# A mixture-of-experts routing stage rearranged: two-part picks, TensorE tile prefix, gates gathered per tile

## The diff under test

The picks are made for tiles 0 to 11 and then for tiles 12 to 15, with the second pick from the logits and not from their exponentials. TensorE computes the running rank over the tiles by bfloat16 matmuls. The one-hot rows are made by ScalarE (Square, then ReLU) for some tiles and by VectorE for the others. The tables have three facts and not six; GpSimd makes none of them. The gates are transposed, stored to DRAM by a DMA that ScalarE issues, and gathered for each slot tile by a third indirect DMA. GpSimd's expert part is unrolled and reads its indices straight from the tables. The filler matmuls go from 28 to 20 before the tables and 24 behind them. The core of the diff:

```diff
-WARM = 28
+WARM = 20, 24
+CUT = 12
...
+    ohb = [OHBflat[:, 0:CUT * E], OHBflat[:, CUT * E:TILES * E]]
+    pe.wait_ge(s_bf16_made, 1)
     pe.wait_ge(s_picks, 1)
...
+    mm(psCount, ohb[0], ONESB, start=True, stop=True).then_inc(s_counted, 1)
...
+    mm(psRank[0], TRIB, ohb[0], start=True, stop=False)
+    pe.wait_ge(s_counts, 1)
+    mm(psRank[0], CNT[0:CUT * E, :], PASTB[0:CUT * E, 0:CUT * E], start=False, stop=True).then_inc(s_ranked, 1)
+    mm(psRank[1], CNT[0:CUT * E, :], PASTB[0:CUT * E, CUT * E:(TILES + 1) * E], start=True, stop=False)
+    pe.wait_ge(s_picks, 2)
+    mm(psRank[1][:, 0:(TILES - CUT) * E], TRIB, ohb[1], start=False, stop=False)
+    for t in range(CUT, TILES):
+        past = TILES - t
+        last = mm(psRank[1].rearrange("p (t e) -> p t e", e=E)[:, t + 1 - CUT:, :], ONESB,
+                  OHB[:, t, :].unsqueeze(1).to_broadcast([P, past, E]), start=False, stop=t == TILES - 1)
+    last.then_inc(s_ranked, 1)
+    def keep_warm(count):
+        for n in range(count):
+            last = mm(PS[6][:, 0:P], const(C_IDENT, P), const(C_IDENT, P), start=n == 0, stop=n == count - 1)
+        last.then_inc(s_warmed, 1)
+    keep_warm(WARM[0])
+    def tables(k, tiles):
+        for t in tiles:
+            n = (k, t)
+            last = mm(psTables, ROW1[:, k, t, :], TILE1[:, :, k, t, :], start=n == (0, CUT), stop=n == (1, 7))
+        return last
+    pe.wait_ge(s_tile_hot, 3)
+    pe.wait_ge(s_row_hot, 1)
+    tables(0, range(CUT, TILES))
+    pe.wait_ge(s_row_hot_act, 1)
+    tables(0, range(CUT))
+    pe.wait_ge(s_tile_hot, 6)
+    tables(1, range(CUT, TILES))
+    pe.wait_ge(s_row_hot, 2)
+    tables(1, range(8, CUT))
+    pe.wait_ge(s_row_hot_act, 2)
+    tables(1, range(8)).then_inc(s_tables_made, 1)
+    pe.wait_ge(s_gates_made, 1)
+    nc.tensor.transpose(psGates, GATE[:, :, :].rearrange("p k t -> p (k t)"), const(C_IDENT, P)).then_inc(s_gates_turned, 1)
+    keep_warm(WARM[1])
...
+    act.wait_ge(s_o_made, TILES)
+    for dst, src in ((TRIB, const(C_TRI, P)), (ONESB, const(C_ONES, P)), (PASTB, const(C_TILES_PAST, (TILES + 1) * E))):
+        last = nc.scalar.activation(dst, src, ACT.Copy)
+    last.then_inc(s_bf16_made, 1)
+    act.wait_ge(s_counted, 1)
+    nc.scalar.activation(CNT[0:CUT * E, :], psCount, ACT.Copy).then_inc(s_counts, 1)
+    act.wait_ge(s_logits_centred, 2)
+    nc.scalar.activation(R[:, 0, :, :], R[:, 2, :, :], ACT.Exp).then_inc(s_logits_exp, 1)
+    act.wait_ge(s_second_known, 2)
+    nc.scalar.activation(SM[:, 4, :], SM[:, 3, :], ACT.Exp).then_inc(s_logits_exp, 1)
+    def row_hot(n, k, tiles):
+        for t in tiles:
+            last = nc.scalar.activation(ROW1[:, k, t, :], const(C_ROWS_DOWN, P), ACT.Square, scale=-1.0, bias=NROW[:, k, t:t + 1])
+        last.then_inc(s_row_squared, 1)
+        act.wait_ge(s_row_squared, n)
+        part = ROW1[:, k, tiles.start:tiles.stop, :]
+        nc.scalar.activation(part, part, ACT.Relu, scale=-2.0, bias=const(C_ONES, 1)).then_inc(s_row_hot_act, 1)
+    act.wait_ge(s_rows_known, 1)
...
+    row_hot(1, 0, range(CUT))
+    row_hot(2, 1, range(8))
...
+    act.wait_ge(s_gates_turned, 1)
+    nc.scalar.activation(GATET, psGates, ACT.Copy).then_inc(s_gates_taken, 1)
+    act.wait_ge(s_gates_taken, 1)
+    act.dma_start(gates.rearrange("(r c) o -> r (c o)", c=P), GATET).then_inc(s_gates_out, 16)
...
-    for k in range(2):
-        pool.wait_ge(s_gate_parts, 1)
-        pool.wait_ge(s_tile_hot, k + 1)
-        for f in range(FACTS - POOL_FACTS, FACTS):
-            pool.tensor_tensor(TILE1[:, f, k], TILE1[:, 0, k], FACT[:, f - 1, k, :].unsqueeze(2).to_broadcast([P, TILES, SLOT_TILES]),
-                               ALU.mult).then_inc(s_pool_facts_hot, 1)
-    def gather(t, u):
+    def gather(t):
         free(pool, s_xg_turned, t - 1)
         pool.sem_inc(s_pool_waits, 1)
-        pool.tensor_copy(SIDX[:, 0, u:u + 1], TAKE[:, bass.ds(t, 1)]).then_inc(s_take_idx, 1)
-        pool.wait_ge(s_take_idx, t + 1)
+        pool.indirect_dma_start(XG[:, t % 2, :], None, xs,
+                                bass.IndirectOffsetOnAxis(ap=TAKE[:, t, 0:1], axis=0)).then_inc(s_xg_in[t % 2], 16)
+    def gather_gate(t):
+        free(pool, s_gate_in[t % 2], 16 * (t // 2))
         pool.sem_inc(s_pool_waits, 1)
...
-    def give(t, u):
-        pool.tensor_copy(SIDX[:, 1, u:u + 1], GIVE[:, bass.ds(t, 1)]).then_inc(s_give_idx, 1)
-        pool.wait_ge(s_give_idx, t + 1)
+        pool.indirect_dma_start(SG[:, t:t + 1], None, gates,
+                                bass.IndirectOffsetOnAxis(ap=TAKE[:, t, 1:2], axis=0)).then_inc(s_gate_in[t % 2], 16)
+    def give(t):
         pool.wait_ge(s_y_ready, t + 1)
         free(pool, s_y_added, 16 * t)
         pool.sem_inc(s_pool_waits, 1)
-        pool.indirect_dma_start(out_rows, bass.IndirectOffsetOnAxis(ap=SIDX[:, 1, u:u + 1], axis=0), Y[:, u, :],
+        pool.indirect_dma_start(out_rows, bass.IndirectOffsetOnAxis(ap=GIVE[:, t:t + 1], axis=0), Y[:, t % 2, :],
                                 None, bounds_check=B * NP - 1, oob_is_err=False,
                                 compute_op=ALU.add).then_inc(s_y_added, 16)
+    pool.wait_ge(s_take_known, 1)
+    pool.wait_ge(s_rows_out, 16 * (TILES // QT))
+    gather(0)
+    gather(1)
+    pool.wait_ge(s_residual_out, 16 * BPT)
     pool.wait_ge(s_tables_known, 1)
...
+    pool.wait_ge(s_gates_out, 16)
+    gather_gate(0)
+    gather_gate(1)
+    for t in range(SLOT_TILES + 1):
         if t + 2 < SLOT_TILES:
...
+            gather(t + 2)
+        if t >= 1:
+            give(t - 1)
+        if t + 2 < SLOT_TILES:
+            gather_gate(t + 2)
...
+    def pick_experts(part):
+        tiles = (slice(0, CUT), slice(CUT, TILES))[part]
+        n = tiles.stop - tiles.start
+        z, zc, u = (R[:, i, tiles, :] for i in (1, 2, 3))
...
+        down, down_valid = all_tiles(const(C_DOWN, E)), all_tiles(const(C_DOWN_VALID, E))
+        dve.wait_ge(s_logits_made, tiles.stop)
+        step(v.tensor_tensor(z, psL[part].rearrange("p (t e) -> p t e", e=E), each(SM[:, 8, tiles]), ALU.mult))
+        step(v.tensor_tensor(z, z, all_tiles(GB[:, :]), ALU.add))
+        step(v.tensor_reduce(best, z, AX.X, ALU.max))
+        v.tensor_tensor(zc, z, each(best), ALU.subtract).then_inc(s_logits_centred, 1)
+        dve.wait_ge(s_logits_centred, part + 1)
+        step(v.scalar_tensor_tensor(u, zc, 0.0, down_valid, ALU.is_ge, ALU.mult))
+        step(v.tensor_reduce(low, u, AX.X, ALU.max))
+        step(v.tensor_tensor(OHK[:, 0, tiles, :], down, each(low), ALU.is_equal))
+        step(v.scalar_tensor_tensor(z, OHK[:, 0, tiles, :], -1e30, zc, ALU.mult, ALU.add))
+        v.tensor_reduce(second, z, AX.X, ALU.max).then_inc(s_second_known, 1)
+        dve.wait_ge(s_second_known, part + 1)
+        step(v.tensor_tensor(z, z, each(second), ALU.subtract))
+        step(v.scalar_tensor_tensor(u, z, 0.0, down_valid, ALU.is_ge, ALU.mult))
+        step(v.tensor_reduce(low, u, AX.X, ALU.max))
+        step(v.tensor_tensor(OHK[:, 1, tiles, :], down, each(low), ALU.is_equal))
+        v.tensor_tensor(OHB[:, tiles, :], OHK[:, 0, tiles, :], OHK[:, 1, tiles, :], ALU.add).then_inc(s_picks, 1)
+    def read_ranks(part):
+        tiles = (slice(0, CUT), slice(CUT, TILES))[part]
+        n = tiles.stop - tiles.start
+        rank, rank_tile = RANK[:, :, tiles], RANKT[:, :, tiles]
+        dve.wait_ge(s_ranked, part + 1)
+        step(v.tensor_tensor(PROD[:, :, tiles, :], OHK[:, :, tiles, :],
+                             psRank[part][:, 0:n * E].rearrange("p (t e) -> p t e", e=E).unsqueeze(1).to_broadcast([P, 2, n, E]), ALU.mult))
+        step(v.tensor_reduce(rank, PROD[:, :, tiles, :], AX.X, ALU.add))
+        step(v.tensor_scalar(rank_tile, rank, 1.0 / P, -(P - 1) / (2 * P), ALU.mult, ALU.add))
+        step(v.tensor_scalar(rank_tile, rank_tile, MAGIC, -MAGIC, ALU.add, ALU.add))
+        v.scalar_tensor_tensor(NROW[:, :, tiles], rank_tile, float(P), rank, ALU.mult, ALU.subtract).then_inc(s_rows_known, 1)
+        dve.wait_ge(s_rows_known, part + 1)
...
+    pick_experts(0)
+    pick_experts(1)
+    read_ranks(0)
+    step(v.tensor_scalar(tiles_each[:, 0:E], psRank[1][:, (TILES - CUT) * E:], 1.0 / P, (P - 1) / P - (P - 1) / (2 * P), ALU.mult, ALU.add))
+    step(v.tensor_scalar(tiles_each[:, 0:E], tiles_each[:, 0:E], MAGIC, -MAGIC, ALU.add, ALU.add))
...
+    read_ranks(1)
+    dve.wait_ge(s_o_turned, TILES)
+    rest = slice(CUT, TILES)
+    v.tensor_tensor(ROW1[:, :, rest, :], NROW[:, :, rest].unsqueeze(3).to_broadcast([P, 2, TILES - CUT, P]),
+                    const(C_ROWS_DOWN, P).unsqueeze(1).unsqueeze(1).to_broadcast([P, 2, TILES - CUT, P]),
+                    ALU.is_equal).then_inc(s_row_hot, 1)
+    step(v.tensor_tensor(PROD, OHK, first_tile.unsqueeze(1).unsqueeze(1).to_broadcast([P, 2, TILES, E]), ALU.mult))
+    step(v.tensor_reduce(SLOTT[:, :, :], PROD, AX.X, ALU.add))
+    step(v.tensor_tensor(SLOTT[:, :, :], SLOTT[:, :, :], RANKT[:, :, :], ALU.add))
...
```

(158 more changed lines are left out.)

90 lines of the change are left out of this document (9 added, 81 removed).

## The program it belongs to

```python
def _L0_ffn_ref(x, gate_w, gate_b, w1, b1, w2, b2):
    D, H, O, E, TOPK = (256, 1024, 256, 8, 2)
    ...
    logits = x_flat @ gate_w.T + gate_b
    probs = jax.nn.softmax(logits * ROUTE_SCALE, axis=-1)
    topk_vals, topk_idx = jax.lax.top_k(probs, TOPK)
    dense_gate = jnp.zeros((N, E), probs.dtype).at[jnp.arange(N)[:, None], topk_idx].set(topk_vals)
    h = jax.nn.relu(jnp.einsum('nd,edh->neh', x_flat, w1) + b1)
    y = jnp.einsum('neh,eho->neo', h, w2) + b2
    out_flat = jnp.einsum('ne,neo->no', dense_gate, y)
    return out_flat.reshape(Bb, Ll, O)
...
h = h + _L0_attn_ref(_layernorm(h, axis=-1), L0_attn_w_q, L0_attn_w_k, L0_attn_w_v, L0_attn_w_o)
h = h + _L0_ffn_ref(_layernorm(h, axis=-1), L0_ffn_gate_w, L0_ffn_gate_b, L0_ffn_w1, L0_ffn_b1, L0_ffn_w2, L0_ffn_b2)
```

## The kernel as it stood

| what | before |
|---|---|
| time, median of 3 (range) | 502.11 us (501.47 to 503.47) |
| the profiled execution's own time; its span | 503.77 us; 502.0 us |
| TensorE matmul busy | 426.2 us (85%) |
| TensorE weight load busy | 382.1 us (76%) |
| VectorE busy | 244.4 us (49%) |
| ScalarE busy | 197.3 us (39%) |
| GpSimd busy | 231.4 us (46%) |
| TensorE's share of the chain that ended last | 62% |

### Profiler output for the unedited kernel

How to read it: one execution, slowest core, us unless ns; L and a number is a source line. 1 busy time by engine, 2 the same in 40 slices (tenths; PEclk the granted TensorE clock), 3 DMA queues, 4 the chain that set the end, 5 groups by cost and what they waited for, 6 DMA issues and landing times.

```text
span 502.0 us, 12254 instructions
## 1 busy us (share of the span) xinstructions
PE 426.2 (85%) x4068; PEld 382.1 (76%) x4069; DVE 244.4 (49%) x642; ACT 197.3 (39%) x573; POOL 231.4 (46%) x283
## 2 busy tenths in 40 slices
PE   5996777687888920499999999999999999999991
PEld 4885555576665920399999999999999999999990
DVE  1799999968986759632222322332232223222310
ACT  1003678778965440004343244234423432343230
POOL 1025756748521203633455546555554555455522
PEclk9999579989985555689999999999999999999997
DMA  8549900000009069410211122121212211211210
GB/s 305 173 134 399 376 5 3 3 3 5 1 24 354 2 202 285 132 31 12 44 30 29 32 42 34 32 39 33 31 25 42 42 27 31 42 31 29 30 19 0
DMA packets 25181, 39.08 MB, mean 78 GB/s; under 512 B 3228, under 2 KB 19228, under 8 KB 24892
## 3 DMA queue, kind: packets, MB, share of 16 engines
q1 hardware_dynamic: 18044, 29.85, 17.6%
q0 software_dynamic: 7104, 8.79, 10.5%
HBM read 30.63 MB, written 8.91 MB: 79 GB/s over the span
## 4 chain that ended last, share of the span: by engine, by line
PE 62%; DVE 10%; issue 2%; ACT 2%; POOL 2%; DMA 1%; POOLq 0%; DVEq 0%; ACTq 0%
PE PS L640 26%; PE PS L648 25%; PE PS L592 2%; PE PS L629 2%; PE PS L618 2%; PE PS L584 1%; PE PS L541 1%; POOL X L844 1%; ACT X L690 1%; PE PS L573 1%; DVE ST L903 1%; DVE W L1049 1%; DVE X L1196 1%; PE PS L612 1%; DVE X L1060 1%
## 5 line engine op out<-in xcount | busy, mean ns | idle before, releaser
L640 PEld LDWEIGHTS PS<-XGT,H 128*128 128x128 f32 x1184 | 137.9, 192 | 3.4 <-issue 1.6
L640 PE MATMUL PS<-XGT,H 128*128 128x128 f32 x1184 | 138.3, 275 | 1.2 <-ACT XGT L758 1.2
L862 POOL DMA_INDIRECT out<-Y,SIDX x37 | 85.2, 2302 | 106.5 <-issue 85.5
L1215 DVE TENSOR_TENSOR Y<-PS,B 128x256 f32<-128x256 f32 x37 | 15.7, 425 | 165.5 <-PE PS L648 165.5
L758 ACT ACTIVATE XGT<-PS 128x256 f32<-128x256 f32 x37 | 14.2, 383 | 190.7 <-PE PS L629 190.7
L648 PE MATMUL PS<-W,HT 128*128 x304 | 68.8, 379 | 0.0
L648 PE MATMUL PS<-W,QI 128*128 x288 | 65.2, 379 | 0.0
L648 PEld LDWEIGHTS PS<-W,HT 128*128 128x128 f32 x304 | 56.4, 190 | 6.9
L1223 DVE COPY H<-W 128x2048 f32 x37 | 45.3, 1227 | 32.6 <-PE PS L640 21.1
L648 PEld LDWEIGHTS PS<-W,QI 128*128 128x128 f32 x288 | 53.4, 190 | 6.5
L853 POOL DMA_INDIRECT XG<-normed_rows,SIDX x37 | 38.6, 1042 | 29.6 <-POOL SIDX L850 29.6
(11 more groups left out here) (167 smaller groups left out, 524.9 us busy)
## 6 DMA issues: line engine op xcount, KB each, us to landing
W<-in_w SPq DMA_DIRECT2D x16, 1024.0 KB, 11.5
W<-in_xp SPq DMA_DIRECT2D x16, 320.0 KB, 2.9
normed_rows<-X SPq DMA_DIRECT2D x4, 512.0 KB, 3.1
out<-H SPq DMA_DIRECT2D x4, 480.0 KB, 7.6
W<-in_attn_w SPq DMA_DIRECT2D x1, 1024.0 KB, 8.8
B<-in_b SPq DMA_DIRECT2D x1, 1024.0 KB, 20.1
W<-in_wt SPq DMA_DIRECT2D x1, 640.0 KB, 3.8
XG<-normed_rows,SIDX POOLq DMA_INDIRECT x37, 2.8
```

The costliest lines, as they stand in the source:

```text
L640: last = mm(psH[u][half][:, h, :], WB[:, u, k, c:c + P], XGT[:, u, k, :], start=k == 0, stop=k == KC - 1)
L862: pool.indirect_dma_start(out_rows, bass.IndirectOffsetOnAxis(ap=SIDX[:, 1, u:u + 1], axis=0), Y[:, u, :], None, bounds_check=B * NP - 1, ...
```

## A guess before measuring

Bound by a serial chain, not an engine's capacity: tables 16 us earlier, first transpose 16.8 us earlier, less 1.8 us for clock and W2 loads, leaving 15 us; expert part unchanged. Predicted 487 us, range 483 to 493 us.

## On the chip

New time over old: 0.9697, so faster.

The kernel after takes 487.57 us (median of 4 runs, 485.85 to 487.99), beside 502.43 us of the kernel before on the same chip (4 runs). The ratio is 0.9697, with a 95% interval of 0.9674 to 0.9720, so 15.2 us less. The profiled execution took 487.99 us; its span is 486.2 us, against 502.0 us before.

A forecast was written before the change was run, and what follows sets the result against it.

The forecast's parts named there:

- its 16 us: End of the routing tables: done at about 197 us instead of 213.2 us, which removes 16 us.
- 0.8 us more: Tables to first expert transpose: transpose near 204 us instead of 220.8, making the sum 16.8 us less, beyond the tables' 16.
- 1.8 us: Deduction for filler at half clock and for W2 loads delaying the first gathers, leaving 15 us.
- 185 and 187 us: Picks and ranks: both parts of the picks end near 182 us, ranks known by these two times.
- 194 us: VectorE's one-hots and two facts for both picks end near this time; ScalarE's rows near 193 us.
- 3 us were taken: From VectorE's one-hots and facts, ending near 194 us, to the tables done at about 197 us.
- two bursts of 6.42 us: Kernel before, routing tables: table factors take GpSimd two bursts of 6.42 us each, which TensorE awaits.
- 5.9 us from the end of the tables to the transpose: Gather: 5.9 us from last table to first transpose before, so it is ready at about 203 us.
- a filler at half clock: Filler behind the tables: clock 0.50 from 186 to 196 us; at half clock it ends 3 us later.
- 6.7 us forecast at full clock: Filler of 24 matmuls behind the tables takes 24/28 of 7.8 us, 6.7 us, ending near 204 us.
- said to cost and gain nothing: Expert part: one 1.0 us gather replaces two index copies per tile; GpSimd was 53% busy, so no cost.
- the strongest way to end slower: Expert part: 4-byte gate gathers make VectorE wait half a microsecond in each of 37 tiles, 18.5 us, giving 506 us.

## Looking back

### Why the prediction was right, and where its terms were off

The forecast was 487 us, in a range of 483 to 493 us, and 487.57 us was measured. The cause it named is the cause of the outcome: the serial chain of routing between the last logits and the first expert tile got shorter, and TensorE, which works without a gap afterwards, passed the gain on to the end. The largest part that a run isolates is GpSimd's products for the gate facts, which TensorE awaited: 7.4 us of the chain and 6.9 us of the time when they alone are left out of the kernel before. The tables are done 18.4 us earlier, counted from the last logits (17.3 against 35.7 us), 3.4 us of that are given back before the second expert tile, and 15.0 us reach the end; the ratio of 0.9697 says 15.2 us. In the forecast's own terms the tables gave 2.4 us more than its 16 us, the way from the tables to the first transpose lost 0.5 us where it counted on 0.8 us more, and behind the first transpose 2.9 us were lost where it allowed 1.8 us. These errors cancel, so the mechanism was right and the closeness of the sum was luck.

- **What the chain lost.** The forecast put the tables at 197 us, 16 us less. They ended at 194 us. 6.9 us of the 18.4 us lie in VectorE's picks and ranks (18.1 against 11.2 us to the first tile one-hot). The start under the last logits is 2.6 us of that, as the run showed whose first picks waited for all logits; the other 4.3 us go with the shorter picks and the ranks by TensorE, which no run took apart. The other 11.6 us lie between the first tile one-hot and the end of the tables (17.6 against 6.0 us): leaving the gate facts alone out of the kernel before (it then applies no looked-up gates) took 7.4 us from it and made the kernel 6.9 us faster, and putting GpSimd's products back into the kernel after added 6.2 us to it. The rest, 4.2 to 5.4 us, fits the row one-hots, which took VectorE 2 x 2.28 us before and take it 1.23 and 0.69 us now, as ScalarE makes the others; that is read from rows, and no run shows it. Nor was the filler ahead of the tables, 20 matmuls, varied. The tables ended nearly 3 us earlier than forecast, and 0.6 us of it is only an earlier start of the last logits. The ranks were known at 183.8 and 185.9 us and not at 185 and 187 us, VectorE's one-hots ended at 192.4 us and not at 194 us, so 1.6 us had been gained by then, and the tables needed only 1.7 us more, where 3 us were taken.
- **The products' length.** That GpSimd's two bursts of 6.42 us were awaited by TensorE was right, but 6.42 us is not their own cost: beside the shorter one-hots of the new code a burst took 4.54 us. Both engines stretch each other: a VectorE product took 0.72 us alone and 1.70 us beside GpSimd's.
- **The gather.** The forecast took 5.9 us from the end of the tables to the transpose. That was the distance from VectorE's last table instruction in the kernel before; from the end of the table matmuls it was already 7.7 us there (213.17 to 220.84 us), where the filler, and not only the gather, led up to the transpose, and it is 8.2 us in the kernel after. The issue comes sooner, as TAKE is made first and no index is copied, but the first gather lands 6.1 us after its issue, where it took 4.0 us. SyncE's loads of the last experts' W2 hold it: with these loads moved behind the gathers it landed in 3.0 us.
- **The clock.** The forecast reckoned that a filler at half clock would end 3 us later, and took 1.8 us off for clock and loads together. That level was read from a stretch in which TensorE was busy 1.23 of 10 us. The filler behind the tables ran at 0.88 and took 6.23 us, less than the 6.7 us forecast at full clock; what cost time was the gap of 1.96 us behind it, after which the first 32 matmuls ran at 0.57 and took 6.54 us instead of 3.81 us. With eight filler matmuls more the clock stayed at 1.00, and the kernel took 485.13 us, by the ratios 2.7 us less.
- **The expert part.** It was said to cost and gain nothing, and the period of a tile is 7.24 us before and 7.25 us after. GpSimd's unrolled code and the missing index copies bought nothing per tile, and the gate gathers, which the forecast named as the strongest way to end slower, made VectorE wait 0.4 us in all from 206 to 470 us.

How much of the overlap of picks and logits is lost again where the clock falls stays open: the ratio of the kernel after with all picks waiting for all logits (0.9690 to 0.9798) is too wide to tell 1.1 us from 2.5 us.

### What to carry to other kernels

When a serial stretch in front of a saturated one gets shorter, look at what its last transfer will now collide with, and size it by a row taken under that traffic, not by one taken when the queues were quiet. Filler work that keeps the clock up has to reach to the arrival of the data; when the chain in front is changed, it has to be fitted again, since here filler that ended 2 us too early cost 2.7 us. And a duration read beside another busy engine is the cost of the pair: before it is subtracted, compare the same instruction where the other engine is quiet.

### What was not expected of the hardware

The first gather of 128 rows landed 3.0 us after its issue at a DMA share of 0.11, with the 1 MB loads of W2 moved behind it, and 6.1 us after it while these loads from SyncE's queue kept the DMA engines at a share of 1.04 to 1.08. The Trainium skill, page "DMA: Bandwidth & Descriptors", section "Queues, rings and completion order", says that a DMA engine serves the queues in turn, a packet at a time. The trace agrees in so far as the gather was slowed to about double and landed at 202.2 us, while the DMA share stayed at 0.92 or more until 206.0 us.

TensorE's granted clock read 1.00 in the idle gap of 1.9 us itself and 0.57 in the 7.9 us behind it. In the run with filler through the gap it read 1.00 in both, and with GpSimd's products put back it read 1.00 in a gap of 1.03 us and behind it. A GpSimd product of 592 bfloat16 elements, whose share in a burst works out as 0.98 us, was recorded at 2.1 us on average in the kernel before and 1.5 us in the kernel after with these products put back, as the record of a product takes in its wait for VectorE by the reading above.
